# Request time of the first weights, unread matrix products at the start, and two casts and one statistics group moved, in a fused attention and feed-forward kernel

### Which function is being tuned?

```python
# x: (8, 4096, 1024) float32
h = layernorm(x)                                  # over the last axis, eps 1e-5
q, k, v = split(h @ w_qkv.T, 3)                   # 16 heads of 64
q, k = relu(q), relu(k)
z = 1 / (einsum('bhd,bhdn->bhn', k.sum(tokens), q) + eps)
context = einsum('bhdn,bhen->bhde', v, k)         # linear attention, no softmax
out = einsum('bhde,bhen->bhdn', context, q) * z
x = x + out @ w_proj.T + b_proj
x = x + relu(layernorm(x) @ w1 + b1) @ w2 + b2    # hidden width 4096
```

### Which lines change?

GpSimd waits for the last chunk of x of block 0, no longer for the first chunk of block 1, before it requests wq. TensorE computes 32 products of the ones with themselves (128 columns) ahead of the statistics of block 0 and 22 products of the ones with the last cast chunk (512 columns) behind them; they go to PSUM bank 5 and nothing reads them. The casts of block 1 move from VectorE to ScalarE, each behind the square of its chunk, and have a semaphore of their own. The statistics of block 7 come one group of eight products (that of v's first half) later; those of block 6 stay where they were.

```diff
             def stats_tile(i, c):
...
-                T.wait_ge(s_cast, 8 * i + c + 1)
+                T.wait_ge(s_cast if i == 0 else s_cast1, c + 1)
...
+            def keep_busy(count, rhs, width):
+
+                for _ in range(count):
+                    T.matmul(PB[5][:, 0:width], onesA[:, :], rhs, start=True, stop=True)
...
             T.wait_ge(s_ones, 1)
+            keep_busy(32, onesA[:, :], 128)
             for c in range(CK):
                 stats_tile(0, c)
+            keep_busy(22, xc0[:, CK - 1, :], NB)
             q_first(0)
...
                 for s in range(NSUB):
-                    kvproj(i, s, 0, 2)
-                    if i == 6 and s == 1:
-                        stats(7)
-                    kvproj(i, s, 2, 3)
-                    if i == 5 and s == 1:
-                        stats(6)
+                    kvproj(i, s, 0, 3)
+                    if i in (5, 6) and s == 1:
+                        stats(i + 1)
                     kvproj(i, s, 3, 4)
...
                 else:
                     A.wait_ge(s_x1f[c], 16)
                     A.activation(sqp[:, 1, c, :], x1f[:, c, :], AF.Square).then_inc(s_sqp, 1)
+                    A.activation(xa[:, 1, c, :], x1f[:, c, :], AF.Copy).then_inc(s_cast1, 1)
...
-                        if i == 5 and s == 1 and jt == 2:
-                            rows(6)
-                        if i == 6 and s == 1 and jt == 1:
-                            rows(7)
+                        if i in (5, 6) and s == 1 and jt == 2:
+                            rows(i + 1)
...
                     shift_direct(i, c)
-                    if i == 0:
-                        cast(1, c)
...
-            G.wait_ge(s_x1f[0], 16)
+            G.wait_ge(s_x0[7], 16)
             for c in range(CK):
                 G.dma_start(wq_sb[:, c, :], wq_d[:, c, :]).then_inc(s_wq[c], 16)
```

More of the change, by code:

```diff
@@ L218, in build_nc @@
         s_cast = S("s_cast")
+        s_cast1 = S("s_cast1")
         s_xa = [S("s_xa0"), S("s_xa1")]
@@ L772, in vector_program, with cast @@
             V = nc.vector
-            def cast(i, c):
-                if i == 0:
[L777 to L781, removed]
+            def cast(c):
+                V.wait_ge(s_x0[c], 16)
+                V.tensor_copy(xc0[:, c, :], x0f[:, c, :]).then_inc(s_cast, 1)
             def sums_of(i):
@@ L981, in vector_program @@
             for c in range(CK):
-                cast(0, c)
+                cast(c)
             rows(0)
```

### Where does the old version spend its time?

The page is one execution under the profiler, slowest core; times in us unless marked ns, Lnnn a source line. Parts: engine busy times, 40 slices in busy tenths (PEclk is TensorE's granted clock), DMA queues, the critical chain, the costliest instruction groups (busy, mean ns, idle before and its releaser), DMA issues.

```text
span 1401.3 us, 18608 instructions; the slowest of 8 cores (1395.8 to 1401.3 us)
## 1 busy us (share of the span) xinstructions
PE 1368.9 (98%) x6406; PEld 627.7 (45%) x6536; DVE 616.5 (44%) x923; ACT 412.9 (29%) x658; POOL 249.7 (18%) x188
## 2 busy tenths in 40 slices
PE   4999999999999999999999999999999999999999
PEld 1444444444444444444444444444444444444444
DVE  4337566581554443553334345433524443452122
ACT  3344444443531321232223113222221321222211
POOL 2031221232140221032003202200320220032000
PEclk7999999999999999999999999999999999999999
DMA  9955335501798003001200300120030003001001
GB/s 194 195 93 100 64 80 120 106 1 61 126 191 179 1 1 151 1 0 61 90 1 1 150 1 1 45 106 1 0 150 1 1 15 136 0 1 61 0 1 61
DMA packets 18155, 89.32 MB, mean 64 GB/s; under 512 B 2304, under 2 KB 2320, under 8 KB 12944
## 3 DMA queue, kind: packets, MB, share of 16 engines
q0 software_dynamic: 4704, 31.48, 13.4%
q1 hardware_dynamic: 13360, 56.63, 11.8%
HBM read 92.30 MB, written 25.17 MB: 84 GB/s over the span
## 4 chain that ended last, share of the span: by engine, by line
PE 92%; DMA 2%; DVE 2%; issue 2%; ACT 1%; another core or an unknown queue 0%; SPq 0%; POOL 0%; DVEq 0%; ACTq 0%; POOLq 0%
PE PB L482 31%; PE PB L469 31%; PE PB L367 14%; PE PB L433 8%; PE PB L353 5%; PE PB L337 1%; DMA wq_sb<-wq 1%; PE PB L376 1%; DMA m_sb<-m_raw 1%; DMA x1f<-xb 1%; DVE lnx L852 0%; SPq L1169 0%; DVE x1b L974 0%; PE PB L406 0%
## 5 line engine op out<-in xcount | busy, mean ns | idle before, releaser
L482 PE MATMUL PB<-h,w 128*128 128x512 bf16 x2007 | 447.1, 379 | 2.2
L469 PE MATMUL PB<-ln,w_sb 128*128 128x512 bf16 x1977 | 438.0, 379 | 2.3 <-ACT h L675 0.3
L675 ACT ACTIVATE h<-PB,b1c_sb 128x512 bf16<-128x512 f32 x256 | 175.5, 687 | 553.9 <-PE PB L469 547.3
L482 PEld LDWEIGHTS PB<-h,w 128*128 128x128 bf16 x2048 | 200.2, 98 | 242.0 <-issue 1.8
L469 PEld LDWEIGHTS PB<-ln,w_sb 128*128 128x128 bf16 x2016 | 197.2, 98 | 238.4 <-issue 0.7
L974 DVE TENSOR_TENSOR x1b<-x1b,PB 128x512 f32<-128x512 f32 x96 | 66.0, 687 | 133.8 <-PE PB L482 133.8
L367 PE MATMUL PB<-wv_sb,lnx 128*128 128x512 bf16 x499 | 114.6, 379 | 0.7
L367 PE MATMUL PB<-wk_sb,lnx 128*128 128x512 bf16 x501 | 114.2, 379 | 0.6
L433 PE MATMUL PB<-qz,m_sb 128*128 128x512 bf16 x501 | 111.2, 379 | 1.1 <-DMA m_sb<-m_raw 0.5
L974 DVE TENSOR_TENSOR x1a<-x1a,PB 128x512 f32<-128x512 f32 x96 | 66.0, 687 | 90.2 <-PE PB L482 90.2
L1060 POOL TENSOR_TENSOR kacc<-kacc,kt 128x1024 f32<-128x1024 f32 x31 | 68.6, 2213 | 203.8 <-ACT kt L624 203.5
(11 more groups left out here) (126 smaller groups left out, 905.0 us busy)
## 6 DMA issues: line engine op xcount, KB each, us to landing
w_sb<-w POOLq DMA_DIRECT2D x8, 1024.0 KB, 19.3
qz<-qsc SPq DMA_DIRECT2D x8, 1024.0 KB, 10.2
w<-w POOLq DMA_DIRECT2D x4, 2048.0 KB, 26.9
x1b<-xb SPq DMA_DIRECT2D x4, 2048.0 KB, 8.2
outb<-x1a SPq DMA_DIRECT2D x16, 512.0 KB, 2.9
outb<-x1b SPq DMA_DIRECT2D x15, 512.0 KB, 2.7
xa<-xb POOLq DMA_DIRECT2D x6, 1024.0 KB, 9.6
x1a<-xb SPq DMA_DIRECT2D x3, 2048.0 KB, 8.3
```

Source lines behind the costliest of these rows:

```text
L469: mm = T.matmul(PB[n % 2][:, :], w1_sb[:, w // 4, c, (w % 4) * 128:(w % 4 + 1) * 128], ln2[:, c, :], start=(c == 0), stop=(c == CK - 1))
L482: mm = T.matmul(PB[2 + m % 2][:, :], w2_sb[k][:, wl, d * 128:(d + 1) * 128], h[:, wl, :], start=(wl == 0), stop=(wl == QW - 1))
L675: A.activation(h[:, wl, :], PB[bank][:, :], AF.Relu, bias=b1c[:, QW * k + wl:QW * k + wl + 1]).then_inc(s_hev, 1)
```

### How long did it take before?

| | |
|---|---|
| time, median of 3 runs | 1401.12 us (lowest 1400.63) |
| the profiled execution | 1402.32 us; span of its slowest core 1401.3 us, of the others from 1395.8 us |
| TensorE (PE) busy | 1368.9 us, 98% of the span |
| VectorE (DVE), ScalarE (ACT), GpSimd (POOL) busy | 616.5, 412.9, 249.7 us |
| granted TensorE clock, 10 to 16, 16 to 22, 22 to 28, 28 to 34, 34 to 40 us | 1.00, 0.55, 0.50, 0.53, 1.00 |
| TensorE busy in the same stretches of 6 us | 3.62, 0.00, 2.72, 5.61, 5.95 us |
| bytes moved by all DMA queues, 0 to 60 us | 11.41 MB, 190 GB/s |
| x of block 1: request to landing, median | 11.2 us |

### What was predicted before the run?

TensorE, busy for 98% of the span, was taken as the bound, so only its idle or slow time could go. Gains of 0.6 + 1.3 + 1.4 = 3.3 us, nearly all reaching the end, gave 1398.0 us, between 1395.8 and 1400.6 us.

### What happened to the run time?

New time over old: 1.0019, so close to no change.

The changed kernel takes 1403.62 us (median of 16 runs), the kernel before 1400.83 us beside it: the ratio is 1.0019, with a 95% interval from 1.0012 to 1.0026. The change costs some 2.8 us, where a gain of 3 us was forecast. Medians here are over all executions; ratios, intervals and means over the cores leave out the executions in which a die ran longer at a lower granted clock. The profiled execution took 1403.37 us, its slowest core 1402.0 us. That of before, at 1402.32 us, lay above the median of its kernel, so the two slowest cores differ by less than the times do. The medians of the cores show it better: 1401.5 and 1400.6 us for the two dies, against 1397.5 and 1398.0 before.

A forecast was written before the change was run, and what follows sets the result against it.

The forecast's parts named there:

- the transfers then take what they took, so chunks 0 and 1 come about 0.6 us earlier: At the start: wq requested at about 15.1 instead of 15.73 us, its transfers as long as before; worth 0.6 us.
- The clock, counted at 1.3 of 2.6 us for the unread products: From 28.39 us to block 1's statistics' end: 40 products at full clock save 2.6 us if it holds; half counted.
- The wait of 1.4 us at the last statistics: TensorE's single wait at block 7's statistics goes when they come one group of 1.7 us later; worth 1.4 us.
- nothing behind waits for those statistics soon: Behind block 7's moved statistics: no later work needs them soon, so the 1.4 us gained there is kept.
- The strongest way to the other side: At the start: wq's request holds block 1's x back; its statistics end the stage some 3 us later, 1404 us; no own chance.

### Why was the prediction wrong?

The forecast was 1398.0 us, 3 us less than before; the kernel takes 1403.62 us against 1400.83 us. The loss lies outside the range that was given, on the other side.

**The main cause.** The early request of wq makes the kernel slower. Alone it takes the kernel from 1400.93 to 1402.41 us, and with it alone undone the changed kernel takes 1401.77 instead of 1403.62 us: 1.5 to 1.9 of the 2.8 us. The mean span over all cores and executions says the same: 1397.4 us before, 1399.5 with the early request alone, 1400.5 with the whole change, 1397.8 with all of it but the request. With the early request the last packets of x of block 1 and the second chunk of wq both land at 27 to 28 us (medians over the cores), where before they landed near 22 and 25 us, and TensorE waits for that chunk.

**Step that failed: "the transfers then take what they took, so chunks 0 and 1 come about 0.6 us earlier".** This is the first term of the sum, 0.6 us for an earlier request. The request did come earlier, by 1.3 us at the median of the cores (14.4 instead of 15.7 us). But wq's first packet started at 17.4 us instead of 17.6 us, so nearly all that was won was spent before any of wq moved; the engines were full with x (from 15 to 18 us x's queue took 96.5% of them on one core). From then on wq's packets ran among the last ones of x of block 1, and these took longer to leave: at 20 us 53 of 2048 packets of x had still to start, where before there were 6. The last chunk of x now lands 14.5 us after its request instead of 10.8 us (medians over the cores), and the second chunk of wq about when that x does, near 28 us. From request to landing the median chunk of wq takes 15.2 us instead of 11.6 us. The first six products of q start 0.4 us earlier, at 22.9 instead of 23.3 us. The second six wait on all eight cores, where five ran them without a break before. The first product of K starts at 59.9 us instead of 57.4 us. The step read the wait on the slowest core of one execution, which already had this late x (its last chunk waited for until 26.8 us), as the state of all cores.

**The clock, counted at 1.3 of 2.6 us for the unread products.** They do hold the clock for the first products of q on most cores: in the changed kernel five of eight ran the first six in 1.46 us, where before none did. After the wait for the second chunk, 2.6 to 4.6 us long, only one ran the second six at that speed. On the slowest core the stretch from the second chunk to the end of block 1's statistics took 28.71 to 39.96 us, 11.25 us, as long as before: nothing was gained there. With the unread products alone the kernel took 1402.31 us against 1401.31 us before, no gain either; its slowest core had lost the clock over an idle time of 5.38 us.

**The wait of 1.4 us at the last statistics: "nothing behind waits for those statistics soon".** This failed as well. The wait went, and the first product of K of block 7 waits 1.4 us for VectorE instead, on every core. VectorE's product of x with rstd takes 0.69 us alone and 2.60 us beside GpSimd's addition of K; the earlier TensorE brought that addition forward onto the last of these products and lengthened it by 1.9 us, on all eight cores. With the statistics put back the kernel took 1403.79 us, as with them moved. So the term of 1.4 us was worth nothing.

**What held.** The strongest way to the other side was named: wq, requested among block 1's transfers, holds x back, for 1404 us. Direction and time were right, the held x too. Its chain was half right: the stage was then ended not by block 1's statistics but by the second chunk of wq. That the time came so close is in part luck, since the request accounts for 1.5 to 1.9 us of the loss and not for the 3 us named.

**Open.** Some 0.8 us of the loss is left when the request is put back (ratio 1.0007, from 0.9997 to 1.0017; 0.4 us in the mean over all cores). Unread products alone and casts alone measure 1.0 and 0.8 us, each with an interval that holds 1; in the mean over all cores the unread products alone cost 1.3 us, on another chip, and the casts alone nothing. These don't add up to one account, so that rest is not assigned. Why the second chunk of wq lands so late while the first does not is not shown either, but the traces narrow it. The landing of each chunk is recorded in 16 steps. On one core of the changed kernel 15 steps of wq's second chunk had come by 23.6 us and the last came at 28.4 us; and on all eight cores this last step lies within 1 us of the last step of x, where before they were 1.4 to 4.7 us apart. That fits one of the 16 engines being behind with both, but the records don't name the engine.

### What carries over to other kernels?

An earlier request is worth something only if the engines have room when it comes: read when its first packet ran, how many bytes its queue moved in the stretch won, and what lands later in return. When the time is the slowest of eight cores, read the stage on all of them; the core on the page may already stand in the state that a change makes general. A wait taken away from one engine moves every engine that follows it in time, so look for the next thing that the same pair of engines shares.

### What did the runs show of the hardware?

- A request by GpSimd of wq had its first packet 1.2 to 2.3 us later on the eight cores when x was out of the way, and 2.3 to 3.6 us later with x's transfers under way (the changed kernel). Made 1.3 us earlier, it brought the first packet 0.2 us forward.
- Once wq's packets ran, the two queues shared the 16 engines: from 18 to 19 us of the changed kernel x's took 31 to 80% of the engines' time, wq's 29 to 79%, by core. The Trainium skill (DMA: Bandwidth & Descriptors, on queues, rings and completion order) says that each engine takes turns between the queues for which it has work; the trace agrees in that both move at once, but doesn't show how large a turn is.
- A VectorE product with both inputs in SBUF went from 0.69 to 2.60 us beside a GpSimd addition. The Trainium skill (SBUF — State Buffer, on who interferes with whom) says that such an operation contends with a GpSimd one that reads SBUF, and that the port pair they share is an exclusive lock; the trace agrees: GpSimd's addition runs from 319.54 to 321.67 us, the product that began at 319.62 us ends at 322.22 us.
- With the unread products alone, the granted clock outlived an idle time of TensorE of 2.53 us on one core (1.00, the next six products took 1.46 us) and was at half after 5.38 us on another (0.50, twelve products took 5.28 us). The length of the idle time alone didn't decide: in the changed kernel one core was at half after 2.65 us (six products took 2.72 us), another at full after 3.40 us (1.46 us).
